# First loads on two queues, the input norm's means apart from the weight foldings, exp's table loaded first, and new orders of work

## The edit

- The first load of the fold weights (l0_q and l0_k) and the load of cols are issued from ACT's queue instead of SP's. ACT issues them before anything else.
- ACT then does one Exp on a 128 x 2 tile (warm), before it waits for cols.
- The products that average the input norm's statistics over partitions (mean64) leave the stream l0_fold on PE and become a stream of their own, l0_means (number 6). On DVE the input norm becomes a stream of its own, l0_norms (number 8).
- TURNS is new for all four engines. On PE the two mean products of group 0 now come right after the folding of Wq and Wk and before the bias products; on DVE the input norm of group 0 and the statistics of group 1 come before bq8 and bo_all. The lists differ in many places up to the middle, and in a few places in their last three lines.

```diff
@@ -106,45 +106,46 @@
 TURNS = dict(
     tensor=(
-        (0, 5), (1, 3), (0, 1), (1, 1), (2, 2), (1, 1), (2, 1), (0, 1), (2, 1), (1, 2), (0, 1), (1, 1), (2, 1), (1, 1), (2, 1), (3, 2), (1, 1),
...
+        (0, 1), (6, 2), (0, 2), (1, 2), (6, 1), (1, 1), (0, 1), (1, 1), (6, 1), (2, 2), (1, 1), (2, 2), (1, 3), (2, 2), (1, 2), (3, 2), (2, 2),
...
-        (3, 1), (2, 1), (4, 1), (2, 1), (3, 1), (2, 1), (3, 2), (5, 1), (4, 1), (5, 1), (4, 1), (5, 1), (4, 1), (5, 1), (4, 1), (5, 12), (4, 1),
-        (5, 6), (4, 1), (5, 1), (4, 2), (5, 2), (4, 1), (5, 4), (4, 2), (5, 1), (4, 4), (5, 1), (4, 2), (5, 2), (4, 1), (5, 1), (4, 2), (5, 4),
-        (4, 1), (5, 1), (4, 6), (5, 2), (4, 1), (5, 5), (4, 1), (5, 1), (4, 2), (5, 3), (4, 5), (5, 8), (4, 2), (5, 1), (4, 1), (5, 8), (4, 1),
+        (3, 1), (2, 1), (3, 2), (5, 1), (4, 1), (5, 1), (4, 1), (5, 1), (4, 1), (5, 1), (4, 1), (5, 12), (4, 1), (5, 6), (4, 1), (5, 1), (4, 2),
+        (5, 1), (4, 1), (5, 5), (4, 3), (5, 1), (4, 3), (5, 1), (4, 2), (5, 2), (4, 1), (5, 1), (4, 2), (5, 4), (4, 2), (5, 1), (4, 4), (5, 1),
+        (4, 1), (5, 1), (4, 1), (5, 5), (4, 1), (5, 1), (4, 2), (5, 3), (4, 4), (5, 1), (4, 1), (5, 7), (4, 2), (5, 1), (4, 1), (5, 8), (4, 1),
...
     vector=(
-        (0, 7), (1, 1), (2, 4), (3, 1), (2, 1), (3, 1), (2, 2), (3, 1), (2, 1), (1, 1), (0, 1), (1, 1), (4, 1), (3, 1), (1, 1), (0, 1), (2, 3),
...
+        (8, 5), (0, 2), (1, 1), (2, 3), (8, 1), (3, 1), (2, 2), (3, 1), (2, 3), (0, 1), (3, 1), (1, 1), (4, 1), (1, 1), (8, 1), (0, 1), (3, 1),
...
@@ -231,6 +232,7 @@
         gnh = sb("gnh", 2, CT)
         eps16 = sb("eps16", 1)
         nhalf = sb("nhalf", PAIRS)
+        warm = sb("warm", PAIRS)
         selfm = sb("selfm", L)
         selfb = sb("selfb", L)
         c_n = sb("c_n", ALL, C)
@@ -369,9 +371,7 @@
                 sp.dma_start(dst, wts_d[:, lo:hi]).then_inc(signal, 16)
 
             samples(0, x_n, x, ld_x[0])
-            weights(fold_w[:, 0:N_QK], 0, N_QK, ld_qk)
             weights(wts[:, 0:N_WTS0 - N_FOLD], N_FOLD, N_WTS0, ld_id)
-            sp.dma_start(cols[:], cols_d).then_inc(ld_cols, 16)
             samples(0, c_n, ctx, ld_ctx[0])
             samples(0, c_w, ctx, ld_ctx[0], True)
             weights(fold_w[:, N_QK:N_FOLD], N_QK, N_FOLD, ld_vo)
@@ -421,12 +421,6 @@
                         last = mm(bank[2][D0 * e:D0 * e + D0, j:j + 1], w("l0_k", j), cols[:, o:o + 1], start=True, stop=True)
                 last.then_inc(fold_p, 1)
                 yield
-                for k in range(2):
-                    if k == 0:
-                        pe.wait_ge(ld_id, 16)
-                    pe.wait_ge(l0_stat, k + 1)
-                    mm(stats[0][:, 2 * k:2 * k + 2], w("mean64"), st0[:, :, 6 + k], start=True, stop=True).then_inc(l0_mean, 1)
-                    yield
                 pe.wait_ge(ld_vo, 16)
                 for b2 in range(2):
                     for t in range(J0):
@@ -440,10 +434,14 @@
                     last = mm(bank[(6, 2)[h % 2]][:, h * D0:(h + 1) * D0], w("l0_v", h // 2)[r, :], w("l0_o", h // 2)[r, :], start=True, stop=True)
                 last.then_inc(fold_p, 1)
                 yield
-                for k in range(2):
-                    pe.wait_ge(l0_stat, 3 + k)
-                    mm(stats[1][:, 2 * k:2 * k + 2], w("mean64"), st0[:, :, 6 + k], start=True, stop=True).then_inc(l0_mean, 1)
-                    yield
+
+            def l0_means():
+                pe.wait_ge(ld_id, 16)
+                for g in range(NG):
+                    for k in range(2):
+                        pe.wait_ge(l0_stat, 2 * g + k + 1)
+                        mm(stats[g][:, 2 * k:2 * k + 2], w("mean64"), st0[:, :, 6 + k], start=True, stop=True).then_inc(l0_mean, 1)
+                        yield
 
             def banks_free(u):
 
@@ -831,7 +829,7 @@
                 yield from mlp(g)
                 yield from layer3(g)
 
-            in_turns((l0_fold(), l0_scores(), l0_turn(), l0_values(), main(0), main(1)), TURNS["tensor"])
+            in_turns((l0_fold(), l0_scores(), l0_turn(), l0_values(), main(0), main(1), l0_means()), TURNS["tensor"])
 
         @block.scalar
         def _(act):
@@ -1046,8 +1044,12 @@
                 yield from mlp(g)
                 yield from layer3(g)
 
+            act.dma_start(fold_w[:, 0:N_QK], wts_d[:, 0:N_QK]).then_inc(ld_qk, 16)
+            act.dma_start(cols[:], cols_d).then_inc(ld_cols, 16)
+            act.wait_ge(const_p, 1)
+
+            A(warm[:], nhalf[:], ACT.Exp)
             act.wait_ge(ld_cols, 16)
-            act.wait_ge(const_p, 1)
             in_turns((l0_fold(), l0_copies(), l0_exps(), l0_turned(), main(0), main(1)), TURNS["scalar"])
 
         @block.gpsimd
@@ -1182,15 +1184,17 @@
                 last.then_inc(l0_xn, 1)
                 yield
 
+            def l0_norms():
+                yield from l0_norm(0)
+                yield from l0_norm(1)
+
             def l0_fold():
-                yield from l0_norm(0)
                 dve.wait_ge(fold_p, 2)
                 V.tensor_scalar(bq8[:], bank[2][:, 0:J0], 0.125, None, ALU.mult).then_inc(fold_v, 1)
                 yield
                 dve.wait_ge(fold_p, 3)
                 V.tensor_tensor(bo_all[:], bank[6][:, D0:D0 + 1], col("l0_bo"), ALU.add).then_inc(fold_v, 1)
                 yield
-                yield from l0_norm(1)
                 dve.wait_ge(ld_self, 32)
                 V.tensor_scalar(selfb[:], selfm[:], 10000.0, -10000.0, ALU.mult, ALU.add).then_inc(const_v, 1)
                 dve.wait_ge(const_v, 1)
@@ -1474,7 +1478,7 @@
                 yield from mlp(g)
                 yield from layer3(g)
 
-            in_turns((l0_fold(), l0_copies(), l0_maxima(), l0_reciprocals(), l0_turned(), l0_residual(), main(0), main(1)), TURNS["vector"])
+            in_turns((l0_fold(), l0_copies(), l0_maxima(), l0_reciprocals(), l0_turned(), l0_residual(), main(0), main(1), l0_norms()), TURNS["vector"])
 
 
 def value_order():
```

More of the change, by code:

```diff
@@ L122 @@
     scalar=(
[8 rows of a table removed]
[8 rows of a table added]
     ),
     gpsimd=(
-        (0, 1), (1, 7), (0, 1), (1, 29), (2, 1), (1, 3), (2, 2), (1, 1), (2, 1), (1, 2), (2, 1), (1, 5), (2, 1), (1, 17), (2, 1), (3, 7), (2, 6),
-        (3, 1), (2, 2), (3, 1), (2, 4), (3, 5), (2, 2), (3, 8),
+        (0, 1), (1, 7), (0, 1), (1, 29), (2, 1), (1, 2), (2, 2), (1, 4), (2, 2), (1, 1), (2, 1), (1, 21), (2, 1), (3, 7), (2, 6), (3, 1), (2, 2),
+        (3, 1), (2, 4), (3, 5), (2, 1), (3, 2), (2, 1), (3, 6),
     ),
     vector=(
[11 rows of a table removed]
[12 rows of a table added]
     ),
```

## The program it belongs to

```python
# layer 0: channels are the 64 rows; 8 heads of 64 channels; 256 queries and keys
mu, var = mean(x, (1, 2)), var(x, (1, 2))                    # over a whole sample
xn  = (x - mu) * rsqrt(var + 1e-5) * gamma + beta
q   = Wq @ xn + bq                                            # (512 x 64) @ (64 x 256)
k,v = split(Wkv @ ctx + bkv)
att = softmax((q * c**-0.25) . (k * c**-0.25))                # 256 x 256, for each head
x   = x + Wo @ (att @ v) + bo
# layer 1: RWKV block: layernorm, token shift, lerps with low-rank tanh terms, decay
#          exp(-exp(w)), r, k, v, g, the recurrence s = a + w * s over 64 tokens,
#          group norm, Wo; then layernorm and a channel mix (relu squared, sigmoid)
# layer 2: self attention with mask, cross attention with mask, MLP with gelu(tanh)
# layer 3: attention over ctx, x + alpha * (probs @ v) @ w_o
```

## The kernel as it stood

| | before |
|---|---|
| time, median of 3 runs | 365.13 us (363.07 to 365.53) |
| profiled execution, its own time | 365.37 us |
| span of the slowest core (core 3) | 363.5 us |
| spans of all cores | 357.8 to 363.5 us |
| PE busy | 309.0 us, 85% of the span |
| DVE busy | 220.3 us, 61% |
| ACT busy | 179.2 us, 49% |
| POOL busy | 121.2 us, 33% |
| chain that ended last | PE 60%, DVE 17%, ACT 11%, issue 8%, POOL 2%, DMA 2% |
| first matmul | 7.73 us |
| ACT's first table load | 9.82 us, 1.28 us long; its copy of the folded weights from 11.12 us, 0.66 us long |
| layer 0's xn, first group | written by DVE from 14.31 us, 0.74 us long |
| last matmul group | begins at 359.28 us |

### Its profile

One profiled execution on the slowest core, in us unless ns is written; L12 is line 12 of the kernel. 1 busy time (PEld: TensorE's weight loads), 2 busy tenths in 40 slices (PEclk: granted clock), 3 DMA queues, 4 the chain that ended last, 5 costly groups with the idle time before them and its releaser, 6 DMA issues.

```text
span 363.5 us, 6454 instructions; the slowest of 8 cores (357.8 to 363.5 us)
## 1 busy us (share of the span) xinstructions
PE 309.0 (85%) x2430; PEld 222.3 (61%) x2430; DVE 220.3 (61%) x489; ACT 179.2 (49%) x487; POOL 121.2 (33%) x128
## 2 busy tenths in 40 slices
PE   1698999999689999989997799995887968797893
PEld 1575665765435767746545568882666746586681
DVE  1446654734447335958975456999877996484203
ACT  0366859767634676545492214444324634354342
POOL 5045446452407550260243052005013752260200
PEclk9999999999959999999999699999699999999998
DMA  6998910000000000000000000000000000000001
GB/s 146 276 311 228 311 41 1 3 2 0 2 0 1 3 0 2 0 2 0 3 0 3 0 0 2 0 2 2 0 3 0 2 3 2 0 2 2 0 0 60
DMA packets 6511, 12.82 MB, mean 35 GB/s; under 512 B 3408, under 2 KB 5584, under 8 KB 5968
## 3 DMA queue, kind: packets, MB, share of 16 engines
q1 hardware_dynamic: 6480, 12.40, 12.2%
HBM read 11.87 MB, written 0.52 MB: 34 GB/s over the span
## 4 chain that ended last, share of the span: by engine, by line
PE 60%; DVE 17%; ACT 11%; issue 8%; POOL 2%; DMA 2%; SPq 0%; DVEq 0%; ACTq 0%; POOLq 0%
PE psum L478 8%; PE psum L519 7%; PE psum L536 7%; PE psum L501 6%; ACT p L885 5%; PE psum L790 4%; PE psum L797 4%; PE psum L542 4%; DVE av L1346 3%; PE psum L484 2%; PE psum L472 2%; PE psum L644 2%; PE psum L759 2%; DVE nm L1238 2%; DMA fold_w<-in_wts_dram 2%
## 5 line engine op out<-in xcount | busy, mean ns | idle before, releaser
L1084 POOL TENSOR_TENSOR p<-p,rs 128x512 f32<-128x512 f32 x64 | 65.6, 1045 | 106.3 <-DVE rs L1246 106.1
L885 ACT ACTIVATE p<-psum,nm 128x256 f32<-128x256 f32 x128 | 59.4, 479 | 28.8 <-DVE nm L1238 25.3
L1238 DVE TENSOR_REDUCE nm<-psum 128x2 f32<-128x512 f32 x64 | 41.9, 682 | 29.4 <-PE psum L478 26.6
L501 PE MATMUL psum<-wts,p 128*128 128x128 f32 x256 | 40.4, 285 | 3.9 <-ACT pt L842 3.1
L478 PE MATMUL psum<-c_n,q 64*128 64x256 f32 x128 | 37.7, 422 | 4.1 <-ACT q L867 2.4
L501 PEld LDWEIGHTS psum<-wts,p 128*128 128x128 f32 x256 | 27.8, 142 | 21.4 <-issue 13.2
L842 ACT ACTIVATE pt<-psum 128x512 f32<-128x512 f32 x48 | 28.3, 601 | 20.6 <-PE psum L501 20.4
L478 PE MATMUL psum<-c_w,q 64*128 64x256 f32 x128 | 37.6, 423 | 0.3 <-ACT p L885 0.3
L519 PE MATMUL psum<-pt,v 128*64 128x256 f32 x256 | 32.7, 388 | 0.5 <-DVE pt L1255 0.5
L478 PEld LDWEIGHTS psum<-c_n,q 64*128 64x128 f32 x128 | 23.1, 198 | 8.6 <-issue 3.1
L885 ACT ACTIVATION_READ_ACCUMULATOR p<-psum,nm 128x1 f32 x128 | 26.9, 210 | 0.0
(11 more groups left out here) (203 smaller groups left out, 617.0 us busy)
## 6 DMA issues: line engine op xcount, KB each, us to landing
wts<-in_wts_dram SPq DMA_DIRECT2D x1, 3072.0 KB, 19.5
wts<-in_wts_dram SPq DMA_DIRECT2D x1, 2240.0 KB, 16.7
wts<-in_wts_dram SPq DMA_DIRECT2D x1, 1664.0 KB, 9.2
wts<-in_wts_dram SPq DMA_DIRECT2D x1, 1536.0 KB, 10.1
fold_w<-in_wts_dram SPq DMA_DIRECT2D x2, 384.0 KB, 5.8
x_n<-in_x_dram SPq DMA_DIRECT2D x4, 128.0 KB, 4.6
c_n<-in_ctx_dram SPq DMA_DIRECT2D x4, 128.0 KB, 5.1
c_w<-in_ctx_dram SPq DMA_DIRECT2D x4, 128.0 KB, 5.2
```

The lines of the kernel that those rows point to most:

```text
L501: last = tr(turn_bank(i)[:, kt * C + qt * P:kt * C + (qt + 1) * P], p0[:, i % 4, qt, kt * P:(kt + 1) * P], ident)
L885: last = A(p0[:, i % 4, qt, :], use_banks(u)[e][:, qt * C:(qt + 1) * C], ACT.Exp, bias=nm0[:, i % 8, qt:qt + 1], accum_out=rs0[:, i % 8, q ...
L1084: GT(p, p, rs0[:, i % 8].unsqueeze(2).to_broadcast([P, 2, C]), ALU.mult).then_inc(l0_div, 1)
L1238: V.tensor_reduce(nm0[:, i % 8, :], two(use_banks(u)[e]), AX, ALU.max, negate=True).then_inc(l0_max, 1)
```

## Forecast, written ahead of the run

The prediction took PE to bound the kernel, busy 85% of the span. From 365.1 us it took 2.3 us for the start and 2.0 us for the orders, giving 360.8 us, range 356.0 to 365.5 us.

## On the chip

The kernel now needs 3.9% less time.

The changed kernel takes 351.0 us where the kernel before takes 365.1 us: the ratio is 0.961, with a 95% interval from 0.956 to 0.967. It is faster by 14 us, or 3.9%. The prediction was 360.8 us with a range down to 356.0 us. One more run of the changed kernel took 396.1 us, with cores 4 to 7 at a granted clock of 0.81 to 0.83; slower runs like this one, which several of the kernels here have, are left out of all comparisons.

A forecast was written before the change was run, and what follows sets the result against it.

The forecast's parts named there:

- the start: First 15 us: fold weights issued earlier from ACT's queue, up to 1.4 us, and bias products off the chain, 0.95 us; together 2.3 us.
- the bias products' term: At the start on PE, before the means' products: the bias products leave the chain of waits, a gain of 0.95 us.
- the table load: At the start on ACT: exp's table load, 1.28 us, leaves from ahead of the folded weights' copy; worth nothing here.
- the lead carries through: After the start: the 2.3 us gained should carry through, because PE is nearly always busy from 20 to 250 us.
- the term for the orders: Mostly the first 200 us: new orders spare the slowest core a clock dip and some idleness in front; counted as 2.0 us.
- the clock: The orders' prize: after 2.4 us without a matmul the granted clock falls to 0.50, costing about 1.7 us a dip.
- The dip priced in the prediction: On PE after 2.4 us without a matmul: eight matmuls take 3.73 us instead of 1.99 us, about 1.7 us.
- the way to the slower side: Behind 200 us: a new PE wait of 2 to 3 us, plus two dips (3.4 us), ends at about 368 us; slower by over 1%: 0.11.

## Review

### Why the prediction was wrong

**The main cause.** The new orders of work let PE, which sets the time of layer 0, stand still less: on a core whose granted clock read 1.00 throughout, PE's idle time between the first product for q and the end of layer 0 fell from 15.4 to 5.6 us, and these 178.3 us became 166.7 us. On each of the eight cores it fell from between 14.2 and 15.5 us to between 5.2 and 6.1 us. With the new orders alone, on the old loads, the kernel took 352.7 us instead of 365.1 us; with the new loads alone it took 362.7 us, and the new orders took it from there to 351.0 us. So the orders are worth 12.4 or 11.7 of the 14.1 us. Moving a single kind of step back to its old place, at three places of PE's list, cost 3.2 us.

**Right in the sum by luck, wrong in its parts: the start, 2.3 us.** The prediction counted 1.4 us for the earlier issue of the fold weights and 0.95 us for taking the bias products out of the chain. With the new loads and the early Exp, but every order as before, the kernel took 362.7 us: they give 2.4 us, with 1.4 to 3.4 us in the interval, and the traces put it down to the loads. On core 3 the fold weights landed at 5.42 instead of 7.73 us, 2.3 us earlier, for an issue 1.4 us earlier. Behind these loads the bias products' term is nothing: the samples of x, which share the transfer now, landed at 6.78 instead of 5.07 us, and PE waits for their statistics anyway; the means' product started at 7.84 us behind the bias products and at 7.96 us without them in front. With the old loads the term is real: there, with the new orders, the first product for q followed the landing of the fold weights 0.95 us sooner than before. And on PE the first product for q is now held by bias products of the value weights, which wait 1.5 us for the second load of fold weights. The Trainium skill, DMA: Bandwidth & Descriptors, section "Issuing engines are not separate DMA queues", says that DMAs from any engine run on the same 16 DMA engines and interleave. The later landing of x agrees with that.

**In line with the prediction, but not tried by itself: the table load, worth nothing.** It takes 1.28 us, now at 1.63 us, where ACT has nothing else to do, and before the change ACT's copy of the folded weights ended at 11.8 us, 3 us before xn. In neither kernel did PE wait for that copy on the slowest core.

**Right: the lead carries through.** With the new loads and the old orders the later stretches took what they had taken before: 83.0 us from the first product for q to the first transposition of layer 1, and 95.5 us from there to the end of layer 0, against 82.6 and 96.7 us.

**Wrong: the term for the orders, 2.0 us, which measured 11.7 to 12.4 us.** This is the step that failed. The prediction said that PE is nearly always busy from 20 to 250 us, looked for the orders' prize in spells of low clock, and counted nothing for PE's waits but some of one long one. But PE was idle for 54.5 us of 363.5 on the slowest core, for 18.3 of the 230 us from 20 to 250 us, and between the first product for q and the end of layer 0 for 15.4 of 178.3 us on core 2. PE's waits on the slowest core were 3.1 us for the turned scores' copy, 2.5 and 2.0 us for banks that exp had not freed, 2.4 us for the copy of q, each the sum of three to five waits. None is over 1.7 us, and no single one looks like a prize. Summed over layer 0 the waits listed on core 2 are 15.1 us, and the new orders took 10.2 us of that. A rewrite of all four lists in just this stretch should have been priced against that sum.

**Right in kind, too small in size, and not the main part: the clock.** The prediction counted on sparing the slowest core one dip of 1.7 us. That core ran layer 0 for 10.2 us at half clock near 100 us, which cost it 3.9 us of busy time (92.4 us against 88.5 us on cores without such a spell), and with the new order no core has such a spell in layer 0. But only two of the eight cores had this one and two a shorter one, and the others gained as well: the fastest cores had a mean granted clock of 0.982 in both kernels and differed by 13.5 us. With the new loads and the old orders no core ran layer 0 at half clock, and against that kernel the new orders still took 11.6 us off layer 0 in the mean of the cores, 9.1 us of it idle time of PE. The dip priced in the prediction, behind a wait of 2.7 us for the group norm, is still there: it comes after a wait of 2.8 us, with eight matmuls in 3.35 us. The Trainium skill, TensorE: Matmul & The Clock Gate, section "HAM oscillation — how this bites in real kernels", tells of a kernel in which each wait for a DMA between two groups of matmuls brought the next group back to the slow clock. The trace agrees at the wait of 2.8 us. Near 100 us it agrees in part: the waits are shorter there, up to 1.53 us before the clock fell, are for DVE and ACT and not for a DMA, and four of the eight cores kept full clock.

**Not happened: the way to the slower side.** No new wait of 2 to 3 us came up on PE behind layer 0. That part of the kernel takes 166.9 instead of 166.0 us in the mean of the cores, with 1.1 us more of idle time of PE in short waits.

### What to carry to other kernels

When a change reorders work, sum all of the busiest engine's waits in the stretch that it reorders, small ones too, and price the change against that sum; here 15 us of waits under 2 us each hid in a stretch that was 91% busy. An engine that works strictly in its list's order has nothing to put into a wait, so each product whose result comes back through another engine wants about that engine's latency in other ready work behind it: here two turning steps of 0.5 us each behind a product whose copy takes 0.85 us. To find where a gain arose, compare the times at which both kernels have done the same work, on every core, and cut the new lists with the old at such a point.

### What the runs showed of the hardware

- The same program's cores differ in their clock. In the kernel before, core 3 had waits of 0.54, 0.78 and 1.53 us on PE between 90 and 98 us, fell to half clock at 98.4 us and stayed there for 10.2 us; core 2 had the same three waits at the same steps and kept full clock. With DVE's reciprocal put back behind the residual at one place, all eight cores fell to half clock at a wait of 1.5 us or within 1.2 us behind it, for 3.4 to 6.9 us. A size taken from the slowest core alone can mislead: at the point where the lists were cut it had gained 3.6 us, the mean of the cores 5.1 us.
- In the first 20 to 23 us on core 2 a product for the scores took 0.63 us, as at half clock, while the profile's clock column reads 1.00; from then on it took 0.38 us. The start's pace is read from the matmuls' own durations.
- The same first load lands at very different times on the eight cores: the fold weights at 7.0 to 9.5 us before and at 4.2 to 5.8 us after, x at 5.0 to 5.5 us before and at 5.7 to 7.2 us after.
- On core 2 the same matmuls kept PE busy 1.8 us less in layer 0 when they came in a denser order (162.9 and 161.1 us); 1.7 us of it is in the 256 turning matmuls (40.0 and 38.3 us). Eight of them in a row took 1.06 us, two groups of four apart from each other 1.29 us.
